# Mamba layer and mixture of experts on eight cores: B of two chunks read from memory, a scaled skip term, a 128-row bias product

## Chip, cores and metric

One Trainium2 chip, 8 cores, one launch. Each core computes one sequence of the batch of 8 (512 tokens by 128 features), with all weights of its own; the cores exchange nothing. The metric is the device time of the slowest core in microseconds (us). Before: 135.01 us, median of 3 runs (134.81 to 135.51).

## What is computed

All in float32. The input of each half is layer-normed, the half's output is layer-normed and added back.

```python
x = x + _layernorm(_L0_attn_ref(_layernorm(x), ...))     # Mamba layer, with its own norm and its own residual
x = x + _layernorm(_L0_ffn_ref(_layernorm(x), ...))      # top-2 of 8 experts

# Mamba: 256 channels d, 16 states n
xi, z  = split(xn @ W_in);  xc = silu(causal_conv4(xi) + conv_b)
dt_lo, Bm, Cm = split(xc @ W_xp, [8, 24])
delta  = softplus(dt_lo @ W_dt + dt_bias);  A = -exp(A_log)
h[t] = h[t-1] * exp(delta[t] * A) + (delta[t] * xc[t]) * Bm[t]     # per channel and state
y[t] = sum_n h[t] * Cm[t] + xc[t] * D_skip                         # the skip term
out  = (y * silu(z)) @ W_out
# experts
w = softmax over the top 2 of (x @ W_router + b_router)
out = sum_e w[e] * (relu(x @ W1[e] + b1[e]) @ W2[e] + b2[e])       # w @ b2 is the output-bias product
```

## The kernel before

The 512 tokens are four chunks (c = 0 to 3) of 128. In the scan, channels lie on the 128 partitions in two halves (NH = 2), tokens along the free axis. The 16 states of a chunk go in 8 pairs (p = 0 to 7), so there are 32 pairs (i = 8c + p). A pair passes five stations:

- **Spread** (TensorE, L840, `spread_b`): two matmuls of a one-hot column against `xd` copy the B row of each state to all 128 partitions, into the last quarter of each half of a PSUM bank `vb` (three banks in turn). `xd` has 88 rows: high and low parts of x_dbl in fp32r, made by VectorE (L1059, L1061, `split_xdbl`).
- **Decay** (ScalarE, L633): four exponentials of 128x127 into `aring`.
- **Drive** (VectorE, L1080, `drive`): `vb = du * B`, 128x512, with `du` = delta * xc from SBUF and B read from `vb` itself. `du` of chunks 1 to 3 is made by GpSimd (L483, `step_input`).
- **Scan** (VectorE, L1094), 128x512 from `aring` (SBUF) and `vb` (PSUM) to `hst` (SBUF); `add_carry` (L1103) first adds what the last chunk carries in, which GpSimd makes in two parts per chunk (L490, `carry`, pairs 0 to 5 and 6 to 7).
- **Product** (GpSimd, L531, `product_of`): `pring = hst * C`, 128x512, C broadcast in SBUF (`cb`) by a DMA from memory; for 14 of 32 pairs GpSimd adds the two states (L536). TensorE then sums by transposing into `ypsum` (L864, `sum_states`), 4 transposes without the add and 2 with it.

The skip term opens the accumulation in `ypsum`: per chunk two fp32 matmuls of `xc` with `diag`, a diagonal matrix of D_skip that GpSimd makes once (L478). In the trace an fp32 matmul leaves two records, a transpose one. VectorE gates the sum (L1109, `gate`), TensorE turns it (L879) and projects it (L887, L889), VectorE and ScalarE norm it (L1013 to L1124), TensorE turns it again (L899) and multiplies by the router (L903). VectorE (L1129 to L1144) and GpSimd (L495 to L514) work out the weights `wr`; TensorE turns them (L907), ScalarE copies them to `wrT` (8 partitions), and `output_biases` (L911) multiplies them by `b2s`, K = 8 rows. Each of 8 experts is 4 matmuls for layer 1 (L927), a relu (L681), 4 matmuls for layer 2 (L943) and an accumulation (L1153).

Each engine runs a fixed order of instructions. The loop over chunk and pair has four steps per pair (32 per chunk); tables give the step at which each part of the chunk one or two behind is done: `PREPARE` for the work of the start, `BEHIND` for the parts between gate and bias product, `LAYER1`, `HIDDEN`, `LAYER2`, `EXPERT` for the experts. On VectorE the order is drive of pair i+1, scan of pair i, carry of pair i+1, then other parts. On GpSimd the other parts stand ahead of a pair's product. At L747 and L751 TensorE runs matmuls on zeros (`keep_busy`).

All transfers named here go through SyncE's queue, in this order: `load_w1(0)`, `store_c(1)`, `load_c(1)`, `load_w1(1)`, `load_w2(0)`, `load_c(2)`, `load_w2(1)`, `load_c(3)`. `store_c` and `load_c` take C through memory and back onto all partitions (1 MB of SBUF per chunk in two halves); each half of W1 and W2 is 1 MB.

Of the kernel before, what the change touches and what calls it, by code (L numbers as in the profile page):

```python
# [5 lines left out]
F32 = mybir.dt.float32  # L6
# [5 lines left out]
P = 128  # L12
# [51 lines left out]
 'act_soft': 10}  # L64
# [126 lines left out]
def mamba_moe_kernel(nc, x, ln_g, ln_b, W_in, conv_w, conv_b, W_xp, W_dt, dt_bias, A_log, D_skip,  # L191
# [21 lines left out]
    FIRST, LAST = 0, NCH - 1  # L213

    ctx = ExitStack()
    with ctx:
# [27 lines left out]
        b2s = sb("b2s", [E, D])  # L244
        brb = sb("brb", [P, E])
        ident = sb("ident", [P, P])
        diag = sb("diag", [P, NH, P])
# [11 lines left out]
        xc = sb("xc", [P, NH, T])  # L259
        gz = sb("gz", [P, NCH, DI])  # L260
        xd = sb("xd", [XR, T], F32R)
# [6 lines left out]
        cb = sb("cb", [P, CBUF, NST, P])  # L268
        aring = sb("aring", [P, RA, 2, NH, P])
# [19 lines left out]
        wrT = sb("wrT", [E, T])  # L289
# [4 lines left out]
        c_dram = nc.dram_tensor("c_dram", [NCH, NST, P], F32, kind="Internal").ap()  # L294

# [24 lines left out]
        diag_made, pad_zeroed, idle_zeroed, ones_made = (sem("diag_made"), sem("pad_zeroed"), sem("idle_zeroed"), sem("ones_made"))  # L320
# [8 lines left out]
        c_stored = sem("c_stored")  # L329
# [52 lines left out]
        def _(sp):  # L382
# [19 lines left out]

            def store_c(g):
# [19 lines left out]
            sp.dma_start(b2s[:, :], b2).then_inc(ffn_loaded, 16)  # L423
            load_w1(0)
            store_c(1)
            load_c(1)
            load_w1(1)
            load_w2(0)
            load_c(2)
            load_w2(1)  # L430
            load_c(3)
# [6 lines left out]
        def _(pool):  # L438
# [36 lines left out]
            def skip_weights():  # L475
                pool.wait_ge(late_copied, 1)
                for h in range(NH):
                    last = pool.tensor_scalar(diag[:, h, :], ident[:, :], late_cols[:, DSC + h:DSC + h + 1], None, ALU.mult)  # L478
                last.then_inc(diag_made, 1)
# [59 lines left out]
            def others(c, s):  # L539
                for k in range(1, NCH):  # L540
                    if STEPS * c + s == STEP_INPUT[k]:
                        step_input(k)
                for k, at in ((c - 2, s + STEPS), (c - 1, s)):
# [6 lines left out]
            skip_weights()  # L550
# [15 lines left out]
        def _(act):  # L566
# [99 lines left out]
            def turn_weights(c):  # L666
                act.wait_ge(wrT_filled, c + 1)
                act.activation(wrT[:, span(c)], work[0:E, 0:P], ACT.Copy).then_inc(wrT_ready, 1)
# [72 lines left out]
        def _(pe):  # L741
# [102 lines left out]
            def skip(c):  # L844

                if c == 0:
                    pe.wait_ge(diag_made, 1)
# [3 lines left out]
                for h in range(NH):  # L851
                    pe.matmul(ypsum[:, h * P:(h + 1) * P], xc[:, h, span(c)], diag[:, h, :], start=(h == 0), stop=False,
                              skip_group_check=True)
# [129 lines left out]
            for c in range(NCH):  # L983
                for p in range(NP):
                    for q in range(4):
                        if q == 0:
                            ahead = NP * c + p + SPREAD_AHEAD
                            if VB <= ahead < NP * NCH:
# [252 lines left out]
```

## Time and profile before

| | |
|---|---|
| median of 3 runs | 135.01 us |
| time of the profiled execution | 134.7 us |
| its span on the slowest core (core 6) | 132.7 us |
| spans of the eight cores | 129.7 to 132.7 us |
| granted TensorE clock, all cores | 0.997 to 1.000 |
| busy: TensorE / VectorE / ScalarE / GpSimd | 115.3 / 91.3 / 98.5 / 76.0 us |

The span runs from the first to the last instruction of the profiled core; the profiled execution's own time is 2.0 us longer. PE is TensorE's matmuls, PEld its weight loads, DVE is VectorE, ACT ScalarE, POOL GpSimd, SP SyncE. "Busy" of TensorE includes modelled ends of matmuls, so the distance between starts, not the length, is what a group costs. A line number is one of the kernel before. Core 6 is meant where no core is named.

### The profile page before, as it was taken

To read this page: it belongs to the slowest core of one execution; us is meant where nothing else is said; L and a number is where in the kernel's file an instruction comes from. 1 tells how busy PE (TensorE), PEld (TensorE's weight loads), DVE (VectorE), ACT (ScalarE), POOL (GpSimd) and SP (SyncE) were. 2 spreads that over 40 slices of the span, in tenths; PEclk is the share of its full clock that TensorE was granted. 3 is DMA by queue.
4 is the path that set the end of the run, shared out by engine and by line. 5 is a ranking of instruction groups with operands and counts; after the bars stand their busy time and mean duration, and the time that the engine had idled before them with its cause. 6 is when DMAs were issued, how large, how long until landed. Compare 5 with 4: busy or idle time off the path is not lost.

```text
span 132.7 us, 2645 instructions; the slowest of 8 cores (129.7 to 132.7 us)
## 1 busy us (share of the span) xinstructions
PE 115.3 (87%) x817; PEld 100.3 (76%) x817; DVE 91.3 (69%) x238; ACT 98.5 (74%) x337; POOL 76.0 (57%) x124
## 2 busy tenths in 40 slices
PE   0517989999896989999999999899999899999980
PEld 0306747575565579999989899899999789999970
DVE  2294578276878869998789999969989524242252
ACT  3367799957897489997869999838999427709831
POOL 4027706976295967999708999972898600530000
PEclk9999999999999999999999999999999999999999
DMA  2650288400498979104500000000000000000001
GB/s 70 114 159 0 58 231 213 179 0 10 82 249 238 328 246 382 64 5 123 193 5 2 2 0 20 0 0 5 0 0 5 20 0 2 0 7 0 0 0 40
DMA packets 6397, 10.12 MB, mean 76 GB/s; under 512 B 1528, under 2 KB 3184, under 8 KB 6384
## 3 DMA queue, kind: packets, MB, share of 16 engines
q1 hardware_dynamic: 5964, 9.83, 25.2%
q10 hardware_dynamic: 420, 0.14, 0.4%
q8 instruction: 6, 0.10, 0.3%
q14 instruction: 7, 0.06, 0.2%
HBM read 9.67 MB, written 0.29 MB: 75 GB/s over the span
## 4 chain that ended last, share of the span: by engine, by line
PE 62%; DVE 14%; issue 8%; ACT 6%; POOL 4%; DMA 4%; SPq 1%; DVEq 0%; POOLq 0%
PE opsum L943 15%; PE hpsum L927 13%; PE ypsum L864 7%; DMA xs<-in_L_attn_x 4%; PE work L747 3%; PE hpsum L778 3%; PE vb L840 3%; PE ypsum L943 3%; PE vb L927 3%; DVE vb L1080 2%; DVE hst L1094 2%; PE work L806 2%; DVE stc L1013 2%; PE work L889 1%; PE opsum L795 1%
## 5 line engine op out<-in xcount | busy, mean ns | idle before, releaser
L531 POOL TENSOR_TENSOR pring<-hst,cb 128x512 f32<-128x512 f32 x32 | 40.8, 1276 | 10.3 <-DMA cb<-c_dram 6.7
L633 ACT ACTIVATE aring<-delta,Amat 128x127 f32<-128x127 f32 x128 | 41.0, 396 | 0.0
L1094 DVE TENSOR_TENSOR_SCAN hst<-aring,vb 128x512 f32<-128x512 f32 x32 | 38.8, 1213 | 1.1 <-ACT aring L633 1.1
L681 ACT ACTIVATE hb<-hpsum,b_cols 128x128 f32<-128x128 f32 x112 | 31.6, 380 | 1.4 <-PE hpsum L927 1.0
L927 PE MATMUL hpsum<-xft,w 128*128 128x128 f32 x224 | 30.3, 280 | 0.0
L943 PE MATMUL opsum<-w,hb 128*128 128x128 f32 x224 | 30.1, 278 | 0.1
L943 PEld LDWEIGHTS opsum<-w,hb 128*128 128x128 f32 x224 | 27.2, 192 | 0.4 <-issue 0.2
L927 PEld LDWEIGHTS hpsum<-xft,w 128*128 128x128 f32 x224 | 27.1, 192 | 0.4
L1080 DVE TENSOR_TENSOR vb<-du,vb 128x512 f32<-128x512 f32 x32 | 21.9, 688 | 4.2 <-PE vb L840 3.7
L1153 DVE SCALAR_TENSOR_TENSOR acc<-opsum,wr,acc 128x128 f32<-128x128 f32 x28 | 9.7, 345 | 10.7 <-PE opsum L943 6.8
L864 PE MATMUL ypsum<-ident,pring 128*128 128x128 f32 x100 | 15.8, 276 | 0.0
L840 PE MATMUL vb<-xd,pick 88*128 88x128 f32 x64 | 14.5, 318 | 1.0 <-DVE hst L1094 1.0
L864 PEld LDWEIGHTS ypsum<-ident,pring 128*128 128x128 f32 x100 | 11.6, 141 | 2.6 <-issue 1.4
L840 PEld LDWEIGHTS vb<-xd,pick 88*128 88x128 f32 x64 | 10.6, 212 | 3.1 <-DVE hst L1094 2.4
L536 POOL TENSOR_TENSOR pring<-pring 128x256 f32<-128x256 f32 x14 | 10.2, 729 | 1.1
L495 POOL TENSOR_SCALAR ex<-lg,mx 128x8 f32<-128x8 f32 x4 | 1.4, 348 | 16.4 <-DVE mx L1132 16.4
L778 PE MATMUL hpsum<-xnT,wconv 128*128 128x384 f32 x16 | 7.7, 622 | 0.0
L573 ACT ACTIVATE rsc<-mvc 128x1 f32<-128x1 f32 x8 | 1.6, 205 | 7.0 <-DVE mvc L1018 7.0
L778 PEld LDWEIGHTS hpsum<-xnT,wconv 128*128 128x128 f32 x16 | 3.7, 252 | 1.8 <-issue 0.9
L465 POOL TENSOR_TENSOR wconv<-win,conv_raw 128x128 f32<-128x128 f32 x8 | 3.8, 514 | 1.7 <-DVE xn L1031 1.7
L681 ACT ACTIVATE hb<-vb,b_cols 128x128 f32<-128x128 f32 x16 | 4.4, 374 | 0.5 <-PE opsum L943 0.5
L747 PE MATMUL work<-idle 128*128 128x512 f32 x10 | 4.7, 602 | 0.0
(139 smaller groups left out, 147.9 us busy)
## 6 DMA issues: line engine op xcount, KB each, us to landing
cb<-c_dram SPq DMA_DIRECT2D x8, 512.0 KB, 6.2
w<-in_L_ffn_W SPq DMA_DIRECT2D x2, 1024.0 KB, 9.9
conv_raw<-in_L_attn_conv_w SPq DMA_DIRECT2D x1, 512.0 KB, 5.0
out_x<-xo SPq DMA_DIRECT2D x4, 64.0 KB, 1.5
xs<-in_L_attn_x SPq DMA_DIRECT2D x1, 192.0 KB, 4.8
win<-in_L_attn_W_in ACTq DMA_DIRECT2D x1, 128.0 KB, 2.7
wz<-in_L_attn_W_in SPq DMA_DIRECT2D x1, 128.0 KB, 4.9
wout<-in_L_attn_W_out SPq DMA_DIRECT2D x1, 128.0 KB
```

The costliest lines, as they stand in the source:

```text
L531: pool.tensor_tensor(pring[:, i % RP, :, :, :], hst[:, 2 * p:2 * p + 2, :, :], cb[:, c % CBUF, 2 * p:2 * p + 2, :].unsqueeze(2).broadcast_ ...
L536: pool.tensor_tensor(pring[:, i % RP, 0, :, :], pring[:, i % RP, 0, :, :], pring[:, i % RP, 1, :, :], ALU.add).then_inc(p_ready, 1)
L633: act.activation(aring[:, i % RA, s, h, 1:P], delta[:, h, c * P + 1:(c + 1) * P], ACT.Exp, scale=Amat[:, h, n:n + 1]).then_inc(exp_done, 1)
L681: last = act.activation(hb[:, i % HID, f, :], hidden_bank(c, e)[:, f * P:(f + 1) * P], ACT.Relu, bias=b1_cols[:, u:u + 1])
L778: last = pe.matmul(hpsum[h][:, 0:REST], wconv[:, k, h * P:(h + 1) * P], xnT[:, k + P:k + T], start=(k == 0), stop=(k == TAPS - 1))
L840: last = pe.matmul(vb[i % VB][:, s, NH - 1, :], pick[:, n:n + 1].broadcast_to([XR, P]), xd[:, span(c)], start=True, stop=True)
L864: last = pe.matmul(ypsum[:, h * P:(h + 1) * P], pring[:, i % RP, s, h, :], ident[:, :], is_transpose=True, start=False, stop=(p == NP - 1 ...
L927: last = pe.matmul(hidden_bank(c, e)[:, f * P:(f + 1) * P], w1[:, e, f * P:(f + 1) * P], xft[:, c, :], start=True, stop=True)
L943: last = pe.matmul(bank[:, 0:D], hb[:, (E * c + e) % HID, f, :], w2[:, e, f, :], start=(f == 0), stop=(f == FC - 1))
L1080: dve.tensor_tensor(v, du[:, :, span(c)].unsqueeze(1).broadcast_to([P, 2, NH, P]), v[:, :, NH - 1, :].unsqueeze(2).broadcast_to([P, 2, NH, ...
L1094: dve.tensor_tensor_scan(hst[:, 2 * p:2 * p + 2, :, :].rearrange("p s h t -> p (s h t)"), aring[:, i % RA, :, :, :].rearrange("p s h t -> ...
L1153: dve.scalar_tensor_tensor(out=acc[:, c, :], in0=expert_bank(c, e)[:, 0:D], scalar=wr[:, c, e:e + 1], in1=acc[:, c, :], op0=ALU.mult, op1= ...
```

## The change

B of chunks 2 and 3 no longer passes through spreads. After x_dbl of chunks 1 to 3, `store_b` writes B of chunks 2 and 3 to memory and `load_b` broadcasts it to `bb` in SBUF, in two halves a chunk (4 DMAs of 512 KB each in SBUF). The drive of these chunks reads B from `bb`. `split_xdbl(1)` converts 128 columns in place of 384. The skip term is scaled by GpSimd into `xcd` (chunk 0 at the start, chunks 1 to 3 in one part at step 27 of chunk 0) and turned by TensorE into `ypsum` with transposes. `b2s` and `wrT` have 128 rows, zeroed by VectorE at the start.

```diff
@@ PREPARE
+ 'pool_skip': 27}
@@ constants and tensors
+    FROM_MEMORY, PARTS = 2, 2
-        b2s = sb("b2s", [E, D])
+        b2s = sb("b2s", [P, D])
-        diag = sb("diag", [P, NH, P])
+        xcd = sb("xcd", [P, NH, T])
-        xd = sb("xd", [XR, T], F32R)
+        xd = sb("xd", [XR, FROM_MEMORY * P], F32R)
+        bb = sb("bb", [P, NCH - FROM_MEMORY, NST, P])
-        wrT = sb("wrT", [E, T])
+        wrT = sb("wrT", [P, T])
+        b_dram = nc.dram_tensor("b_dram", [NCH - FROM_MEMORY, NST, P], F32, kind="Internal").ap()
@@ SyncE
+            def store_b():
+                sp.dma_start(b_dram.rearrange("c n t -> n c t"),
+                             xdc[RANK:RANK + NST, FROM_MEMORY * P:T].rearrange("n (c t) -> n c t", t=P)).then_inc(b_stored, 16)
+
+            def load_b(c):
+                if c == FROM_MEMORY:
+                    sp.wait_ge(b_stored, 16)
+                for part in range(PARTS):
+                    ns = slice(part * NST // PARTS, (part + 1) * NST // PARTS)
+                    sp.dma_start(bb[:, c - FROM_MEMORY, ns, :].rearrange("p n t -> p (n t)"),
+                                 b_dram[c - FROM_MEMORY, ns].rearrange("n t -> (n t)").partition_broadcast(P)
+                                 ).then_inc(b_loaded[c - FROM_MEMORY][part], 16)
...
-            sp.dma_start(b2s[:, :], b2).then_inc(ffn_loaded, 16)
+            sp.wait_ge(bias_zeroed, 1)
+            sp.dma_start(b2s[0:E, :], b2).then_inc(ffn_loaded, 16)
             load_w1(0)
             store_c(1)
             load_c(1)
+            store_b()
             load_w1(1)
             load_w2(0)
+            load_b(2)
             load_c(2)
             load_w2(1)
+            load_b(3)
             load_c(3)
@@ GpSimd
-            def skip_weights():
-                pool.wait_ge(late_copied, 1)
+            def skip_input(g):
+                if g == 0:
+                    pool.wait_ge(late_copied, 1)
+                pool.wait_ge(xc_ready, NH * (g + 1))
                 for h in range(NH):
-                    last = pool.tensor_scalar(diag[:, h, :], ident[:, :], late_cols[:, DSC + h:DSC + h + 1], None, ALU.mult)
-                last.then_inc(diag_made, 1)
+                    last = pool.tensor_scalar(xcd[:, h, group(g)], xc[:, h, group(g)], late_cols[:, DSC + h:DSC + h + 1], None,
+                                              ALU.mult)
+                last.then_inc(skip_scaled, 1)
...
+                if c == 0 and s == PREPARE["pool_skip"]:
+                    skip_input(1)
...
-            skip_weights()
+            skip_input(0)
@@ ScalarE
-                act.activation(wrT[:, span(c)], work[0:E, 0:P], ACT.Copy).then_inc(wrT_ready, 1)
+                if c == 0:
+                    act.wait_ge(route_zeroed, 1)
+                act.activation(wrT[0:E, span(c)], work[0:E, 0:P], ACT.Copy).then_inc(wrT_ready, 1)
@@ TensorE
             def skip(c):
 
+                if c < 2:
+                    pe.wait_ge(skip_scaled, c + 1)
                 if c == 0:
-                    pe.wait_ge(diag_made, 1)
                     pe.wait_ge(xnT_ready, 2)
                 else:
                     pe.wait_ge(gated, c)
                 for h in range(NH):
-                    pe.matmul(ypsum[:, h * P:(h + 1) * P], xc[:, h, span(c)], diag[:, h, :], start=(h == 0), stop=False,
-                              skip_group_check=True)
+                    pe.matmul(ypsum[:, h * P:(h + 1) * P], xcd[:, h, span(c)], ident[:, :], is_transpose=True, start=(h == 0),
+                              stop=False, skip_group_check=True)
...
-                            if VB <= ahead < NP * NCH:
+                            if VB <= ahead < NP * FROM_MEMORY:
                                 spread_b(ahead // NP, ahead % NP)
@@ VectorE
+            dve.memset(b2s[:, :], 0.0).then_inc(bias_zeroed, 1)
+            dve.memset(wrT[:, :], 0.0).then_inc(route_zeroed, 1)
...
             def split_xdbl(g):
-                n = P if g == 0 else REST
+                n = P if g == 0 else (FROM_MEMORY - 1) * P
+                to = span(0) if g == 0 else slice(P, FROM_MEMORY * P)
...
-                dve.tensor_copy(xd[:, group(g)], work[0:XR, 0:n]).then_inc(xd_high, 1)
+                dve.tensor_copy(xd[:, to], work[0:XR, 0:n]).then_inc(xd_high, 1)
...
             def drive(c, p):
...
-                dve.wait_ge(b_filled, i + 1)
                 v = vb[i % VB][:, :, :, :]
+                if c < FROM_MEMORY:
+                    dve.wait_ge(b_filled, i + 1)
+                    b = v[:, :, NH - 1, :]
+                else:
+                    if p % (NP // PARTS) == 0:
+                        dve.wait_ge(b_loaded[c - FROM_MEMORY][p // (NP // PARTS)], 16)
+                    dve.wait_ge(scan_done, i - VB + 1)
+                    b = bb[:, c - FROM_MEMORY, 2 * p:2 * p + 2, :]
                 dve.tensor_tensor(v, du[:, :, span(c)].unsqueeze(1).broadcast_to([P, 2, NH, P]),
-                                  v[:, :, NH - 1, :].unsqueeze(2).broadcast_to([P, 2, NH, P]), ALU.mult).then_inc(drive_done, 1)
+                                  b.unsqueeze(2).broadcast_to([P, 2, NH, P]), ALU.mult).then_inc(drive_done, 1)
```

## Rows read from the trace of the kernel before

**Rows 1.** Page: shares of the chain that ended last, by engine.
```profile
PE 62%; DVE 14%; issue 8%; ACT 6%; POOL 4%; DMA 4%; SPq 1%; DVEq 0%; POOLq 0%
```
**Rows 2.** Busy time in four stretches, with granted clock, DMA share, GB/s.
```profile
52.30:61.40 9.10, 9.10 (x79) 8.64 (x77) 8.92 (x18) 9.10 (x36) 8.84 (x12) 1.00 0.16 58
73.30:84.40 11.10, 11.02 (x95) 10.76 (x95) 10.48 (x21) 10.64 (x41) 10.39 (x14) 1.00 0.02 7
95.70:105.00 9.30, 9.20 (x79) 8.82 (x79) 7.87 (x15) 8.44 (x32) 8.62 (x10) 1.00 0.03 9
105.00:129.00 24.00, 23.04 (x198) 22.02 (x196) 8.22 (x34) 13.04 (x51) 2.92 (x10) 1.00 0.00 1
```
**Rows 3.** Groups of instructions by line and shape.
```profile
L531 POOL TENSOR_TENSOR pring<-hst,cb 128x512 f32<-128x512 f32 x32 | 40.8, 1276 | 10.3 <-DMA cb<-c_dram 6.7 <-DVE hst L1094 1.9 <-PE ypsum L864 1.4
...
L478 POOL TENSOR_SCALAR diag<-ident,late_cols 128x128 f32<-128x128 f32 x2 | 1.4, 691 | 0.0
```
**Rows 4.** TensorE's timeline of chunk 3: start, length, line, instruction.
```profile
97.01 0.48 PE L911 MATMUL work<-b2s,wrT 8*128 8x128 f32 x2
97.43 1.16 PE L927 MATMUL hpsum<-xft,w 128*128 128x128 f32 x8
98.42 0.60 PE L864 MATMUL ypsum<-ident,pring 128*128 128x128 f32 x4
98.78 0.42 PE L840 MATMUL vb<-xd,pick 88*128 88x128 f32 x2
...
99.97 0.60 PE L864 MATMUL ypsum<-ident,pring 128*128 128x128 f32 x4
...
101.31 1.06 PE L943 MATMUL opsum<-w,hb 128*128 128x128 f32 x8
```
**Rows 5.** The chain that ended last: start, length, piece.
```profile
21.03 0.85 PE ypsum L852 x4
```
**Rows 6.** GpSimd's timeline around the end of chunk 0.
```profile
34.64 0.72 POOL L483 TENSOR_TENSOR du<-delta,xc 128x256 f32<-128x256 f32 x1 [1.45 <-ACT delta L620]
36.45 0.27 POOL L490 TENSOR_TENSOR carried<-a_first,hst 128x24 f32<-128x24 f32 x1 [1.10 <-ACT a_first L640]
...
38.09 1.28 POOL L531 TENSOR_TENSOR pring<-hst,cb 128x512 f32<-128x512 f32 x1
```
**Rows 7.** Core 1: a product; xf and first du (ns min/median/max, starts).
```profile
45.32 1.27 POOL L531 TENSOR_TENSOR pring<-hst,cb 128x512 f32<-128x512 f32 x1
...
L1124 DVE TENSOR_SCALAR xf<-x,mvc,rsc x4: 346/346/836, 45.8 to 110.9; 128x128 f32<-128x128 f32 x4
...
L1068 DVE TENSOR_TENSOR du<-delta,xc x2: 399/502/606, 13.8 to 14.1; 128x128 f32<-128x128 f32 x2
```
**Rows 8.** Core 6: VectorE's xo beside a product; all drives (ns min/median/max).
```profile
79.74 0.34 DVE L1169 SCALAR_TENSOR_TENSOR xo<-acc,rso,x 128x128 f32<-128x128 f32 x1
...
79.85 1.37 POOL L531 TENSOR_TENSOR pring<-hst,cb 128x512 f32<-128x512 f32 x1
...
L1080 DVE TENSOR_TENSOR vb<-du,vb x32: 674/685/719, 14.9 to 100.4; 128x512 f32<-128x512 f32 x32
```
**Rows 9.** Core 6, timelines: first drive of chunk 2; third of chunk 3.
```profile
57.17 0.70 DVE L1080 TENSOR_TENSOR vb<-du,vb 128x512 f32<-128x512 f32 x1
...
84.76 0.69 DVE L1080 TENSOR_TENSOR vb<-du,vb 128x512 f32<-128x512 f32 x1
85.36 1.21 DVE L1094 TENSOR_TENSOR_SCAN hst<-aring,vb 128x512 f32<-128x512 f32 x1
...
57.03 1.27 POOL L531 TENSOR_TENSOR pring<-hst,cb 128x512 f32<-128x512 f32 x1
...
84.49 1.28 POOL L531 TENSOR_TENSOR pring<-hst,cb 128x512 f32<-128x512 f32 x1
```
**Rows 10.** DMA issues of C (us to landing); fifth expert's layer 2, chunk 0.
```profile
cb<-c_dram SPq DMA_DIRECT2D x8, 512.0 KB, 6.2
...
62.83 1.06 PE L943 MATMUL opsum<-w,hb 128*128 128x128 f32 x8
```

More of the change, by code:

```diff
@@ L63 @@
  'pe_dt': 21,
- 'act_soft': 10}
+ 'act_soft': 10,
+ 'pool_skip': 27}
 LEAD = {0: 7, 1: 3, 2: 2, 3: 1}
@@ L319, in mamba_moe_kernel @@
                                                         sem("w_folded"), sem("wxp_made"))
-        diag_made, pad_zeroed, idle_zeroed, ones_made = (sem("diag_made"), sem("pad_zeroed"), sem("idle_zeroed"), sem("ones_made"))
+        skip_scaled, pad_zeroed, idle_zeroed, ones_made = (sem("skip_scaled"), sem("pad_zeroed"), sem("idle_zeroed"), sem("ones_made"))
+        bias_zeroed, route_zeroed = sem("bias_zeroed"), sem("route_zeroed")
         norm, rs_ready, xn_ready, xh_ready = sem("norm"), sem("rs_ready"), sem("xn_ready"), sem("xh_ready")
@@ L328, in mamba_moe_kernel @@
         dt_filled, delta_ready, du_ready = sem("dt_filled"), sem("delta_ready"), sem("du_ready")
-        c_stored = sem("c_stored")
+        c_stored, b_stored = sem("c_stored"), sem("b_stored")
+        b_loaded = [[sem(f"b_loaded{c}{part}") for part in range(PARTS)] for c in range(FROM_MEMORY, NCH)]
         c_loaded = [sem(f"c_loaded{k}") for k in range(CBUF)]
@@ L1058, in split_xdbl @@
                     dve.wait_ge(xdc_ready, g + 1)
-                dve.tensor_copy(xd[:, group(g)], work[0:XR, 0:n]).then_inc(xd_high, 1)
+                dve.tensor_copy(xd[:, to], work[0:XR, 0:n]).then_inc(xd_high, 1)
                 dve.wait_ge(xd_high, g + 1)
-                dve.tensor_tensor(xd[LOW_ROW:XR, group(g)], work[LOW_ROW:XR, 0:n],
-                                  xd[LOW_ROW:XR, group(g)].bitcast(F32), ALU.subtract).then_inc(xd_ready, 1)
+                dve.tensor_tensor(xd[LOW_ROW:XR, to], work[LOW_ROW:XR, 0:n], xd[LOW_ROW:XR, to].bitcast(F32), ALU.subtract
+                                  ).then_inc(xd_ready, 1)
             def first_step_input():
```

## The prediction

> **What bounds the kernel.** I read the chain that ended last first: 62% of it is TensorE and 14% VectorE [rows 1]. That asks for less work on TensorE, which is what the spreads, the skip term and the bias product offer. But the chain names one releaser at each step, so I looked at the busy time of all engines in the stretches that end with a gate [rows 2]. Here the reader is to see that up to the gates of chunks 1, 2 and 3 GpSimd is as full as TensorE: 8.84 of 9.10 us, 10.39 of 11.10 and 8.62 of 9.30, VectorE hardly less in the first two. Only after 105 us does TensorE stand alone (23.04 of 24.00, GpSimd 2.92). Between each gate and the turn of the routing weights the work runs through VectorE, ScalarE and GpSimd one after the other. So a microsecond less on TensorE is a microsecond less in the time only behind the last gate, and anything that lengthens GpSimd or VectorE before it is paid.
>
> **Spreads.** 16 of 32 go. With a spread between them, 4 transposes and one expert's 8 records take 99.97 - 98.42 = 1.55 us; without one 101.31 - 99.97 = 1.34 [rows 4]. So a spread costs 0.21, 16 of them 3.4 us of TensorE. The last one goes ahead of the gate of chunk 3; none is in the stretch that TensorE bounds alone. They lie beside full GpSimd stretches or ahead of waits for the norm and the routing. I count 0 on the path.
>
> **Skip term.** Two records per chunk in place of four. In chunk 0 the four stand on the chain with 0.85 us [rows 5]; half is 0.4, and it stays on the way to x_dbl and the step sizes: -0.4. The later ones save 0.2 each ahead of a wait: 0.
>
> **The scaled input.** GpSimd makes two 128x384 tensor_scalars at step 27 of chunk 0, behind the first `du` and ahead of the carry. The trace has 128x128 at 0.69 [rows 3]: three times that is 4.1 us for both. The lower end is the pace of a product, 1.276 / 512 an element with its start included [rows 3]: 384 of them are 0.96, 1.9 for both. In between lies 0.69 for the first 128 elements and that pace for the other 256, 0.69 + 0.64 = 1.33 each: I take 2.7, as a long instruction pays its start once. Cover: GpSimd now waits 1.1 for the first decays between 35.36 and 36.45 [rows 6]; the wait of 1.45 before `du` lies ahead and covers nothing. Left are 1.6 us. Queued behind are the carry (VectorE's carry addition of chunk 1 waits for it), and the products of pairs 6 and 7, the last of which now starts at 38.09 and lets the gate of chunk 0 go. So +1.6, net of the skip term +1.2 (bounds +0.4 and +2.6). The scaling of chunk 0 costs what the diagonal did. VectorE's shorter split of x_dbl saves time ahead of its wait for `du`: 0.
>
> **The drive reads two operands from SBUF.** This is the large term. Before, B came from PSUM, only `du` from SBUF, and all 32 drives took 0.67 to 0.72 us, whatever GpSimd did [rows 8]. After it both operands are in SBUF, like those of `xo` (L1169) and of the first `du` (L1068). When `xo` starts at 79.74, a product that starts at 79.85 takes 1.37 in place of 1.27 [rows 3, 8]; the same 0.1 is on all eight cores. The other way round, on core 1 a product runs from 45.32 to 46.59, and the tensor_scalar `xf` that begins at 45.8 takes 0.84 in place of 0.35, so it ends just behind the product [rows 7]; its other three, with GpSimd idle, take 0.35. L1068, a tensor_tensor with two SBUF inputs, takes 0.40 once and 0.61 the other time for the same shape, beside GpSimd's folding of the weights [rows 7]. So such an instruction and one of GpSimd that reads SBUF exclude each other, and the later waits.
>
> Price for one drive: VectorE waits for the rest of GpSimd's instruction (0 to 1.27). GpSimd's next one waits for the drive: at least the 0.1 that `xo` with a quarter of the elements costs it, at most the 0.60 between the starts of a drive and the scan behind it [rows 9]. 384 more elements at the drive's pace (0.60 / 512 at most) add 0.4 to that 0.1: I take 0.5.
> The Trainium skill (SBUF — State Buffer, "Who interferes with whom") says that a VectorE instruction with two SBUF inputs contends with a GpSimd instruction that reads SBUF, whoever is first holds the interface for its whole instruction, and the other fully blocks. Taken to the letter this makes GpSimd's loss 0.6 rather than 0.5, and the sum about 1 us larger; the `xo` row, with 0.1 for an instruction of 0.34, speaks for the smaller price.
>
> The 16 drives, in order:
> - Two ahead of the gate of chunk 1. The first starts at 57.17, the product at 57.03 [rows 9]; it waits 1.1, and the last scan of chunk 1, on which GpSimd's carry and last product wait, comes 1.1 later. GpSimd's loss of 0.5 for the first hides in that; the second costs it 0.5. With a further 0.1 on VectorE's side the gate is +1.7.
> - The one behind that gate meets a product as well, and the scan behind it stands ahead of the norm's statistics. Between 0 and 1.0; I take +0.4, as VectorE has a little idle there.
> - Two (the fifth and the thirteenth, one in each routing) fall among GpSimd's small routing instructions; each holds one of them up: +0.4 each, +0.8. Two more (the fourth and the twelfth) find GpSimd idle: 0.
> - Five ahead of the gate of chunk 2, in a stretch in which GpSimd is free for 0.71 of 11.10 [rows 2]. 5 x 0.5 = 2.5. The free time is mostly waiting for scans, which come later too, so it absorbs little: +2.4 (at least 1.8).
> - One behind the gate of chunk 2: the drive at 84.76, the product since 84.49 to 85.77 [rows 9]: VectorE waits 1.0, then the scan and the statistics: +0.9.
> - Three ahead of the gate of chunk 3: 1.5 less the free 0.68 [rows 2]: +0.8.
> Sum of this part: 1.7 + 0.4 + 0.8 + 2.4 + 0.9 + 0.8 = 7.0.
>
> **The bias product.** From its start at 97.01 to the transposes at 98.42 there are its two records and one expert's eight, 1.41 us; ten records at the pace of the rows without a spread (1.34 / 12 = 0.11) take 1.12 [rows 4]. With 128 rows like its neighbours it should keep that pace. Saving between 0 and 0.4, I take 0.3, and only the last of the four lies where TensorE is alone: -0.3.
>
> **Transfers.** SyncE issues five more, 2 MB into SBUF. The second half of W2 comes behind B of chunk 2. Now the transfers are done early in the first stretch (DMA share 0.16 of 9.10 us, 1.5 us [rows 2]), so by about 54; one transfer of C's 512 KB lands 6.2 after its issue in the median [rows 10], and taking that long for the two more side by side puts it at about 60. Its first user is at 62.83 [rows 10] and moves later by all that is counted above. B of chunk 3 has 20 us. The wait for the zeroed `b2s` and the two memsets fall in the start, where VectorE waits for x. All 0.
>
> **Sum.** 1.2 + 7.0 - 0.3 = +7.9 on the profiled execution's 134.7: 142.6 us. That execution is 0.3 under the median of 135.01, inside what runs differ by.
>
> **Rivals.**
> - *The exclusion is weaker than priced:* VectorE's waits hide or are short, and only GpSimd's 0.5 for each of the ten drives ahead of the three gates is paid, less what it is free there: 5.0 - 0.26 - 0.71 - 0.68 = 3.3, so 1.2 + 3.3 - 0.3 = +4.2, 138.9. For it: the two L1068 differ by only 0.2, the waiting that is seen for a tensor_tensor. Against: 0.49 of waiting for `xf`, up to the product's very end [rows 7].
> - *No exclusion for an instruction that writes PSUM:* then remain +1.2 for the scaled input, -0.3 for the last bias product, and some 0.6 where TensorE and VectorE are a bit late before the last two gates: +0.3, 135.0. For it: no row has two SBUF inputs and a PSUM output. Against: what collides is the reading.
> - *Faster, TensorE as the bound:* every record taken from TensorE counts, since it is busy for 98% or more of the three stretches [rows 2]. 3.4 for spreads, 0.4 + 3 x 0.2 for skips, 4 x 0.3 for bias products are 5.6, less the 1.6 for scaling: -4.0, 130.7. It decides where GpSimd would have room before the gates; the 0.26, 0.71 and 0.68 us that it is free speak against it, and so does the exclusion.
> - *The second half of W2 late:* if it lands after 64, each us is paid, perhaps +2 on top.
>
> **Chances.** Exclusion as priced 0.72 (139.5 to 145.5), weaker 0.13, none 0.08, TensorE as the bound 0.04, transfers late 0.03. About 0.5% (0.7 us) is what a measurement of this kernel can tell from no change. Faster: the TensorE case and a little of the case without exclusion, 0.05. Same: most of the latter, 0.06. Slower: 0.89. The range has to take in the weaker exclusion, and at the top the long scaling (+1.4) with 0.6 for 0.5 on the drives (+1): 138.0 to 145.5.
>
> **What the profile after would show.** Right: drives of chunks 2 and 3 with a mean well over 0.69 (I expect 1.0 to 1.4) while those of chunks 0 and 1 stay at 0.69; products beside them over 1.27, up to 1.8; TensorE's busy share down, with waits for GpSimd's products and for the gates; GpSimd's scaling 1.2 to 1.4 each and the gate of chunk 0 later by about 1.2. Wrong: drives at 0.69 throughout beside products at 1.27 (no exclusion), or scaling hidden in a longer wait for the first decays.

## The result, and the profile after

The changed kernel takes 141.24 us (median, 140.22 to 141.38) against 134.91 for the kernel before in the same comparison: a ratio of 1.045, 95% interval 1.039 to 1.051, so 6.3 us slower. The forecast was +7.9. Ratios leave out executions in which one die was disturbed, medians do not, so the two can differ a little; durations in us below are differences of medians, with the kernel before run on the same chip.

The page of the changed kernel (slowest core: core 1, span 139.0; 132.7 before) gives each engine's busy time, share and instructions, and the shares of the chain. It has less work on TensorE and more on GpSimd, and the chain that ended last has moved off TensorE: 44% in place of 62% [rows 1], GpSimd 13% in place of 4%.

```profile
PE 114.2 (82%) x777; PEld 96.6 (69%) x777; DVE 94.6 (68%) x240; ACT 98.2 (71%) x337; POOL 83.9 (60%) x126
...
PE 44%; DVE 17%; POOL 13%; issue 10%; ACT 10%; DMA 3%; SPq 1%; DVEq 0%; POOLq 0%
```

The groups by line and shape (busy us, mean ns) of the same page follow. The drive is L1121, the product L557 (1276 before [rows 3]), the addition L562 (729 before):

```profile
L557 POOL TENSOR_TENSOR pring<-hst,cb 128x512 f32<-128x512 f32 x32 | 42.3, 1326 | 8.3 <-DMA cb<-c_dram 4.7
...
L1121 DVE TENSOR_TENSOR vb<-du,vb 128x512 f32<-128x512 f32 x16 | 10.9, 687 | 4.4 <-PE vb L870 3.5
L1121 DVE TENSOR_TENSOR vb<-du,bb 128x512 f32<-128x512 f32 x16 | 13.4, 836 | 0.0
L562 POOL TENSOR_TENSOR pring<-pring 128x256 f32<-128x256 f32 x14 | 11.6, 826 | 1.1
```

The same instruction, the same shape: 687 ns where B lies in PSUM, 836 where it lies in SBUF; over 16 drives VectorE loses 2.4 us. It is not the place of the operand by itself: where GpSimd is idle a drive from SBUF takes no longer than one from PSUM, as VectorE's timeline on core 1 shows.

```profile
69.78 0.69 DVE L1121 TENSOR_TENSOR vb<-du,bb 128x512 f32<-128x512 f32 x1
```

GpSimd's own instructions, which were not touched, are longer too: 0.05 for each of 32 products is 1.6 us, 0.1 for each of 14 additions 1.4. The timelines of both engines on core 1 (start, length) show how. First GpSimd, then VectorE:

```profile
58.73 1.71 POOL L557 TENSOR_TENSOR pring<-hst,cb 128x512 f32<-128x512 f32 x1
60.51 0.73 POOL L562 TENSOR_TENSOR pring<-pring 128x256 f32<-128x256 f32 x1
61.20 0.66 POOL L516 TENSOR_TENSOR carried<-a_first,hst 128x8 f32<-128x8 f32 x1
...
72.64 0.79 POOL L523 TENSOR_SCALAR room<-mx 128x1 f32<-128x1 f32 x1
...
76.29 1.34 POOL L495 TENSOR_SCALAR xh<-xs,mv,rs 128x128 f32<-128x128 f32 x1
```

```profile
58.58 0.74 DVE L1121 TENSOR_TENSOR vb<-du,bb 128x512 f32<-128x512 f32 x1
...
60.67 1.13 DVE L1121 TENSOR_TENSOR vb<-du,bb 128x512 f32<-128x512 f32 x1
...
72.58 0.69 DVE L1121 TENSOR_TENSOR vb<-du,bb 128x512 f32<-128x512 f32 x1
...
76.25 0.72 DVE L1121 TENSOR_TENSOR vb<-du,bb 128x512 f32<-128x512 f32 x1
```

Where the drive starts first (58.58, 72.58, 76.25) GpSimd's instruction is 0.44 to 0.54 longer: the product 1.71 for 1.27, `room`, a single column, 0.79 where it took 0.32 one chunk earlier, `xh` 1.34 for 0.80. Where an addition started first (60.51 to 61.24), the drive of 60.67 takes 1.13, to 61.80, and the carry behind the addition, begun beside this drive, takes 0.66, to 61.86; its like at 86.81, with no drive beside it, takes 0.20.

Most drives begin while a GpSimd instruction runs, wait for its rest and hold up the next one. Behind gate 2 on cores 0, 3, 5, 6 and 7 the rest is 1.0 us of a product's 1.27; VectorE's and GpSimd's timelines on core 6:

```profile
88.81 1.55 DVE L1121 TENSOR_TENSOR vb<-du,bb 128x512 f32<-128x512 f32 x1
```

```profile
88.54 1.27 POOL L557 TENSOR_TENSOR pring<-hst,cb 128x512 f32<-128x512 f32 x1
89.89 1.06 POOL L562 TENSOR_TENSOR pring<-pring 128x256 f32<-128x256 f32 x1
```

Because the engines run fixed orders, the starts of the four gates (L1109 before, L1150 after) are good milestones: they cut the span into stretches. From VectorE's timelines (us):

| start of gate | c = 0 | 1 | 2 | 3 | end of span |
|---|---|---|---|---|---|
| before, core 6 | 40.11 | 61.91 | 84.42 | 105.83 | 132.7 |
| after, core 6 | 41.55 | 63.88 | 88.47 | 111.89 | 138.2 |
| after, core 1 | 40.79 | 64.42 | 89.83 | 112.76 | 139.0 |

As lengths of stretches, core 6: 21.8 becomes 22.3, 22.5 becomes 24.6, 21.4 becomes 23.4, and the last 26.9 becomes 26.3. The loss is in the stretches with the 16 drives; the last one, TensorE's alone, is shorter. Gate 0 itself varies by 2.7 us over the cores of the kernel before, so for what happens ahead of it I take the mean over the cores: the aggregation behind gate 0 (L1018, L1051 after) starts at 41.9 before (40.3 to 43.0) and at 43.4 after (42.0 to 44.4), +1.5.

### The profile page after: what moved, and what is told of

Same layout as the page of the kernel before. It is cut to its first block, busy times and chain, and to the rows that moved or that the text cites. A ratio compares the mean times of both kernels' runs of the same rounds, so it can differ in the third digit from the quotient of the medians.

```text
span 139.0 us, 2579 instructions; the slowest of 8 cores (135.7 to 139.0 us)
## 1 busy us (share of the span) xinstructions
PE 114.2 (82%) x777; PEld 96.6 (69%) x777; DVE 94.6 (68%) x240; ACT 98.2 (71%) x337; POOL 83.9 (60%) x126
## 4 chain that ended last, share of the span: by engine, by line
PE 44%; DVE 17%; POOL 13%; issue 10%; ACT 10%; DMA 3%; SPq 1%; DVEq 0%; POOLq 0%
PE opsum L974 9%; PE hpsum L958 7%; POOL pring L557 5%; DVE vb L1121 4%; PE ypsum L895 4%; DVE hst L1135 4%; PE hpsum L781 4%; PE hpsum L808 3%; ACT aring L661 3%; DMA xs<-in_L_attn_x 3%; PE ypsum L974 3%; PE vb L958 3%; ACT hb L711 2%; PE work L836 2%; POOL pring L562 1%
## 5 line engine op out<-in xcount | busy, mean ns | idle before, releaser
L557 POOL TENSOR_TENSOR pring<-hst,cb 128x512 f32<-128x512 f32 x32 | 42.3, 1326 | 8.3 <-DMA cb<-c_dram 4.7
L958 PEld LDWEIGHTS hpsum<-xft,w 128*128 128x128 f32 x224 | 27.7, 195 | 0.5 <-ACT hb L711 0.5
L895 PE MATMUL ypsum<-ident,pring 128*128 128x128 f32 x100 | 16.7, 283 | 6.0 <-POOL pring L562 3.2
L1121 DVE TENSOR_TENSOR vb<-du,vb 128x512 f32<-128x512 f32 x16 | 10.9, 687 | 4.4 <-PE vb L870 3.5
L1121 DVE TENSOR_TENSOR vb<-du,bb 128x512 f32<-128x512 f32 x16 | 13.4, 836 | 0.0
L562 POOL TENSOR_TENSOR pring<-pring 128x256 f32<-128x256 f32 x14 | 11.6, 826 | 1.1
L870 PE MATMUL vb<-xd,pick 88*128 88x128 f32 x32 | 7.8, 345 | 0.5 <-DVE hst L1135 0.5
L870 PEld LDWEIGHTS vb<-xd,pick 88*128 88x128 f32 x32 | 5.8, 232 | 2.5 <-DVE hst L1135 1.8
L684 ACT ACTIVATE yg<-work 128x256 f32<-128x256 f32 x4 | 1.5, 384 | 7.7 <-PE work L910 7.7
L781 PE MATMUL hpsum<-idle 128*128 128x512 f32 x8 | 5.4, 810 | 0.0
```

The costliest lines, as they stand in the source:

```text
L557: pool.tensor_tensor(pring[:, i % RP, :, :, :], hst[:, 2 * p:2 * p + 2, :, :], cb[:, c % CBUF, 2 * p:2 * p + 2, :].unsqueeze(2).broadcast_ ...
L562: pool.tensor_tensor(pring[:, i % RP, 0, :, :], pring[:, i % RP, 0, :, :], pring[:, i % RP, 1, :, :], ALU.add).then_inc(p_ready, 1)
L781: pe.matmul(hpsum[1][:, :], idle[:, 0:P], idle[:, :], start=True, stop=True)
L870: last = pe.matmul(vb[i % VB][:, s, NH - 1, :], pick[:, n:n + 1].broadcast_to([XR, P]), xd[:, span(c)], start=True, stop=True)
L895: last = pe.matmul(ypsum[:, h * P:(h + 1) * P], pring[:, i % RP, s, h, :], ident[:, :], is_transpose=True, start=False, stop=(p == NP - 1 ...
L958: last = pe.matmul(hidden_bank(c, e)[:, f * P:(f + 1) * P], w1[:, e, f * P:(f + 1) * P], xft[:, c, :], start=True, stop=True)
```

## The experiments

The theory: VectorE with two SBUF inputs and GpSimd reading SBUF exclude each other. Rivals: the loss is that of the transfers or of GpSimd's scaling; TensorE is the bound and the spreads count. The kernel before took 134.62 beside experiments 1 to 4, 134.51 beside 5 to 8, 134.9 beside 9 to 12.

**1. The collision alone.**

```diff
+        bz = sb("bz", [P, 2, P])
...
+            dve.memset(bz[:, :, :], 0.0).then_inc(bz_made, 1)
...
+                b = bz[:, :, :] if c >= 2 else v[:, :, NH - 1, :]
...
-                                  v[:, :, NH - 1, :].unsqueeze(2).broadcast_to([P, 2, NH, P]), ALU.mult).then_inc(drive_done, 1)
+                                  b.unsqueeze(2).broadcast_to([P, 2, NH, P]), ALU.mult).then_inc(drive_done, 1)
```

> The kernel before with one change: the drives of chunks 2 and 3 read B from a small zeroed SBUF tensor in place of their PSUM bank, so B is left out of these chunks and their outputs. All spreads, matmuls and transfers stay. Theory (VectorE with two SBUF inputs and GpSimd's SBUF reads exclude each other): slower by about 5 us (4 to 7), the 16 drives with a mean over 0.80 us, products beside them up to 1.7. Rival (no exclusion, the loss of the change comes from its transfers and the scaled skip input): within 0.5 us of before, drives at 0.69.

Measured: 141.19, ratio 1.048 (1.045 to 1.051): +6.6. One operand's place, nothing else, costs about what the whole change costs. The stretches between the gates take 23.0, 24.6 and 23.5 on core 6, where the kernel before takes 21.8, 22.5 and 21.4: 5.3 us, and 23.0 to 23.1 in the first one on all eight cores. About another 1.0 lies ahead of gate 0 (mean of the cores 40.0, before 39.0), where no drive reads `bz` yet; what it comes from is open. The groups by line and shape of this kernel:

```profile
L533 POOL TENSOR_TENSOR pring<-hst,cb 128x512 f32<-128x512 f32 x32 | 42.4, 1329 | 11.6 <-DMA cb<-c_dram 5.1 <-DVE hst L1100 3.7 <-PE ypsum L866 2.8
...
L1086 DVE TENSOR_TENSOR vb<-du,bz 128x512 f32<-128x512 f32 x16 | 14.2, 888 | 0.1
...
L1086 DVE TENSOR_TENSOR vb<-du,vb 128x512 f32<-128x512 f32 x16 | 10.9, 686 | 3.6 <-PE vb L842 3.5
```

888 ns from SBUF, 686 from PSUM, in one kernel.

**2. The change without the collision.**

```diff
-                    b = bb[:, c - FROM_MEMORY, 2 * p:2 * p + 2, :]
+                    b = v[:, :, NH - 1, :]
```

> The change with one part altered: the drives of chunks 2 and 3 read what is left in their own PSUM bank in place of the B in SBUF, so B is left out of these chunks. No spreads for them, all transfers, scaling and the 128-row product stay. Theory: the exclusion is gone and with it 5 us or more, 135.0 to 136.0 in all (before 134.9), GpSimd's scaling being what is left. Rival (TensorE is the bound, so the spreads taken away count once the exclusion is gone): 131 to 133.

Measured: 135.88, ratio 1.0083 (1.0060 to 1.0105): +1.3. So 5.0 us of the change's 6.3 go with the operand's place, and rather more with the exclusion, as one collision is left in this kernel: on all eight cores `xo` of chunk 1 (VectorE, two SBUF inputs, like the drives) meets a product and waits for the whole of it, and the stretch to gate 3 takes 22.2 in place of the 21.1 of experiment 5's core 0. VectorE's and GpSimd's timelines on core 7:

```profile
104.07 1.44 DVE L1210 SCALAR_TENSOR_TENSOR xo<-acc,rso,x 128x128 f32<-128x128 f32 x1
```

```profile
102.83 2.53 POOL L557 TENSOR_TENSOR pring<-hst,cb 128x512 f32<-128x512 f32 x2
```

The expectation put all that is left down to GpSimd's scaling; this 1.1 is not. All 32 drives are at the pace of before, and so are the products, as this kernel's groups by line and shape show:

```profile
L557 POOL TENSOR_TENSOR pring<-hst,cb 128x512 f32<-128x512 f32 x32 | 40.6, 1271 | 9.2 <-DMA cb<-c_dram 6.4 <-PE ypsum L895 1.3 <-DVE hst L1135 1.3
L1121 DVE TENSOR_TENSOR vb<-du,vb 128x512 f32<-128x512 f32 x32 | 21.9, 687 | 4.1 <-PE vb L870 3.2 <-POOL du L509 0.8
```

**3. B from memory alone**, skip term and bias product as before (the diff is against the changed kernel).

```diff
-        b2s = sb("b2s", [P, D])
+        b2s = sb("b2s", [E, D])
-        xcd = sb("xcd", [P, NH, T])
+        diag = sb("diag", [P, NH, P])
-        wrT = sb("wrT", [P, T])
+        wrT = sb("wrT", [E, T])
...
-            skip_input(0)
+            skip_weights()
```

> Only B of chunks 2 and 3 from memory; skip term and bias product as before. Theory: nearly all of the loss is here, +5 to +6 against before, 140 to 141. Rival (the scaled input on GpSimd is the main cost): +2 or less.

Measured: 140.0, ratio 1.036 (1.032 to 1.041): +5.4. The theory's size.

**4. The other two parts alone**, spreads and drives as before (the diff is against the kernel before).

```diff
-        b2s = sb("b2s", [E, D])
+        b2s = sb("b2s", [P, D])
-        diag = sb("diag", [P, NH, P])
+        xcd = sb("xcd", [P, NH, T])
-        wrT = sb("wrT", [E, T])
+        wrT = sb("wrT", [P, T])
...
-            skip_weights()
+            skip_input(0)
```

> Only the scaled skip term and the 128-row bias product; all spreads stay, the drive as before. Theory: +1.3 for the scaling of chunks 1 to 3 (2.47 on GpSimd), -0.4 in it already counted for chunk 0, -0.6 for the bias product: +0.3 to +1.0 against before. Rival (TensorE's records count everywhere): -1 to -2.

Measured: 135.25, ratio 1.0047 (1.0017 to 1.0076): +0.6. Together with 3 this gives 6.0 of the change's 6.3.

**5. The bias product alone** (against the kernel before).

```diff
-        b2s = sb("b2s", [E, D])
+        b2s = sb("b2s", [P, D])
-        wrT = sb("wrT", [E, T])
+        wrT = sb("wrT", [P, T])
```

> Only the bias product over 128 rows. Theory: counts where TensorE is alone, behind the last gate, 0.3 to 0.6 less than before, 134.0 to 134.4; the stretch from the last gate to the end 0.4 to 0.6 shorter. Rival (all four count): -1.2. Rival (rows are no matter): 0.

Measured: 134.37 against 134.51, ratio 0.9926 (0.988 to 0.997), so by the ratio about 1.0 us faster, somewhat more than forecast; its executions reach from 132.5 to 134.9. The stretches are clearer. Behind the last gate it takes 26.3 us on core 0 where the kernel before takes 26.8: -0.5 to -0.6. TensorE's timeline on core 1 of the changed kernel, with the two records of the product and what follows:

```profile
101.95 1.12 PE L974 MATMUL opsum<-w,hb 128*128 128x128 f32 x8
102.91 0.39 PE L942 MATMUL work<-b2s,wrT 128*128 128x128 f32 x2
103.13 1.06 PE L958 MATMUL hpsum<-xft,w 128*128 128x128 f32 x8
104.02 0.60 PE L895 MATMUL ypsum<-ident,pring 128*128 128x128 f32 x4
```

From the product's start to the transposes it is 1.11 us where it was 1.41 [rows 4]: the full 0.3 that was counted. The other 0.3 lies ahead of it: on core 0 the product starts 14.0 behind the last gate where it started 14.3, and 0.2 of that is there at the turn of `xf` (5.45 for 5.62). Why `xf` is sooner stays open.

One reason for the spread is seen between the cores. The stretch ahead of the last gate takes 21.1 us on core 0 and 22.2 on core 1. VectorE's timeline on core 0:

```profile
102.03 0.35 DVE L1175 SCALAR_TENSOR_TENSOR xo<-acc,rso,x 128x128 f32<-128x128 f32 x1
```

On core 1, VectorE's timeline:

```profile
100.28 1.46 DVE L1175 SCALAR_TENSOR_TENSOR xo<-acc,rso,x 128x128 f32<-128x128 f32 x1
101.66 0.34 DVE L1159 SCALAR_TENSOR_TENSOR acc<-opsum,wr,acc 128x128 f32<-128x128 f32 x1
```

GpSimd's:

```profile
99.01 2.57 POOL L533 TENSOR_TENSOR pring<-hst,cb 128x512 f32<-128x512 f32 x2
```

And TensorE's, with the idle time ahead of the instruction and what ended it:

```profile
102.14 1.13 PE L947 MATMUL opsum<-w,hb 128*128 128x128 f32 x8 [1.13 <-DVE acc L1159]
```

The second of the two products begins half way through 2.57 us from 99.01, at about 100.3, and `xo` at 100.28: a tie. On core 1 the product has it, so `xo` waits for the whole product (1.46), `acc` comes 1.1 later and TensorE waits 1.13 for it. On core 0 `xo` has it and takes 0.35; there the two products take 2.70 in place of 2.57, the 0.1 of [rows 8].

**6. Bias product, and the skip term of chunk 0 alone.** The scaling of chunks 1 to 3 is left out of the edit; they use `diag` as before.

```diff
+            skip_first()
             skip_weights()
...
                 for h in range(NH):
+                    if c == 0:
+                        pe.matmul(ypsum[:, h * P:(h + 1) * P], xcd[:, h, :], ident[:, :], is_transpose=True, start=(h == 0),
+                                  stop=False, skip_group_check=True)
```

> The bias product over 128 rows, and the skip term scaled and turned for chunk 0 alone, where GpSimd is idle until C has landed; chunks 1 to 3 keep the diagonal, which GpSimd makes behind it. Theory: the -0.4 of chunk 0 without the 2.5 of GpSimd's scaling, and the bias product's -0.5: -0.9, about 133.7. Rival (the chain's 0.4 at the start is lost in a later wait): same as the bias product alone.

Measured: 133.95, ratio 0.9965 (0.9940 to 0.9990): faster than before by 0.35%, less than forecast, and not to be told from the bias product alone (their intervals overlap). The 0.4 at the start is not shown as a gain of its own. In the profiled execution, the slowest of all with 135.41, `xo` waits for a product here too on cores 1 and 3, whose last stretch before the gate takes 22.2 in place of 21.1.

**7. The scaled skip term alone** (against the kernel before).

```diff
-        diag = sb("diag", [P, NH, P])
+        xcd = sb("xcd", [P, NH, T])
...
+                if c == 0 and s == PREPARE["pool_skip"]:
+                    skip_input(1)
```

> Only the scaled skip term as in the change. Theory: scaling 2.5 less the 1.1 in which GpSimd waits anyway, less 0.4 for chunk 0: +1.0, 135.6. Rival (hidden): -0.4.

Measured: 136.23, ratio 1.0141 (1.0110 to 1.0173): +1.7, 0.7 more than forecast. The aggregation behind gate 0 starts 1.5 later in the mean of the cores, as in the changed kernel. The scaling itself is as counted, 2.47 for both; GpSimd's timeline on core 1 of the changed kernel, to be read against [rows 6]:

```profile
34.01 0.72 POOL L509 TENSOR_TENSOR du<-delta,xc 128x256 f32<-128x256 f32 x1 [1.45 <-DVE hst L1135]
34.71 2.47 POOL L503 TENSOR_SCALAR xcd<-xc,late_cols 128x384 f32<-128x384 f32 x2
37.15 0.27 POOL L516 TENSOR_TENSOR carried<-a_first,hst 128x24 f32<-128x24 f32 x1
...
38.77 1.27 POOL L557 TENSOR_TENSOR pring<-hst,cb 128x512 f32<-128x512 f32 x1
```

The wait of 1.10 ahead of the carry [rows 6] is gone, as counted. What was not counted is TensorE's clock. On core 7 the stretch from gate 0 to gate 1 takes 22.8, on core 5 21.6. Core 7 in windows (busy PE, PEld, DVE, ACT, POOL, then granted clock, DMA):

```profile
38.00:40.00 2.00, 1.07 (x9) 0.81 (x8) 1.19 (x2) 1.97 (x8) 2.00 (x4) 1.00 1.06 138
40.00:42.00 2.00, 1.11 (x8) 0.76 (x8) 1.43 (x3) 0.54 (x3) 1.84 (x3) 1.00 0.90 240
42.00:44.00 2.00, 1.88 (x8) 1.40 (x9) 1.51 (x6) 1.04 (x4) 1.83 (x2) 0.68 1.01 372
44.00:46.00 2.00, 2.00 (x4) 0.86 (x3) 1.97 (x5) 0.49 (x2) 1.25 (x3) 0.50 1.00 351
```

Waiting for the late products, TensorE is busy for 1.07 and 1.11 of 2.00 us; then the clock is at 0.50, which is 1.2 GHz, and the matmuls on zeros, which stand in the order ahead of the turn of `xf`, take their time: six of them 4.30 us on core 7, 2.74 on core 5 of the same execution. TensorE's timeline on core 7:

```profile
42.99 4.30 PE L757 MATMUL hpsum<-idle 128*128 128x512 f32 x6
```

And on core 5:

```profile
43.32 2.74 PE L757 MATMUL hpsum<-idle 128*128 128x512 f32 x6
```

**8. Half of the drives** (against the changed kernel).

```diff
-    FROM_MEMORY, PARTS = 2, 2
+    FROM_MEMORY, PARTS = 3, 2
-            load_b(2)
```

> The change with B from memory for chunk 3 alone (8 drives in place of 16, 8 spreads more, 1 MB less loaded). Theory: the loss follows the drives that lie ahead of a gate beside GpSimd's work. Left are 2 ahead of the gate of chunk 2, one behind it, and those of chunk 3: +2.5 to +3.5 against before, 137.1 to 138.1. Rival (a fixed cost of the transfers or of the missing work on TensorE): as slow as the change, 141.

Measured: 138.64, ratio 1.032 (1.028 to 1.036): +4.1, more than forecast. Part of the excess is TensorE's clock: on six cores it falls and the first stretch takes 22.7 to 22.8, on cores 4 and 6 it does not and takes 21.5; the slowest, core 0, has a span of 136.6, core 4 134.0. On core 4, with no fall of the clock, the stretches are 21.5, 23.7, 23.4, 26.2. So chunk 3's drives cost all of the 2.0 ahead of gate 3 and 1.2 of the 2.1 ahead of gate 2, where its first two lie; chunk 2's cost the rest. The eight average 1019 ns, the sixteen of the change 836: a drive waits longer where its order falls badly, not in proportion to the number.

**9. More matmuls on zeros for the clock**: experiment 7 with four more at steps 31, 33 and 34 of the loop, while the end of chunk 0 is waited for (table of `keep_busy`).

```diff
+ 31: 2,
+ 33: 1,
+ 34: 1,
```

> The scaled skip term alone, with four more matmuls on zeros on TensorE in the steps in which it waits for GpSimd's late products of chunk 0. Of the skip term alone the gate of chunk 0 is about 1.3 later on all cores, and on the two cores whose granted clock fell to 1.2 GHz at 42 to 46 us the stretch to the next gate is 1.3 longer. Theory: the fall comes from TensorE idling ahead of it; with more work there no core shows it, and the slowest core is 1 us sooner than with the skip term alone, 135.2. Rival (the fall has nothing to do with it): as slow, 136.2.

Measured: 138.34, ratio 1.025 (1.021 to 1.029). No core's granted clock is under 0.998 in any of its four executions, where 26 of the 48 cores in the six executions of experiment 7 show 0.987, and the stretch to gate 1 is 21.5 to 21.6 on all eight, as forecast; but gate 0 stands at 41.3 to 43.7 on the cores, against 39.1 to 41.2 without them: 2 us, more than the 1.3 that they save, so the time misses both forecasts (135.2 and 136.2). With TensorE's idle time filled the fall is gone, which fits the idle time as the cause, though the four matmuls also shift what follows; filling it this way costs more than the fall.

**10 and 11. GpSimd's additions moved to TensorE**, with and without B from memory.

```diff
- 2: [1, 1, 0, 1, 0, 1, 1, 0],
- 3: [1, 1, 0, 0, 1, 0, 0, 0]}
+ 2: [0, 0, 0, 0, 0, 0, 0, 0],
+ 3: [0, 0, 0, 0, 0, 0, 0, 0]}
```

> B of chunks 2 and 3 from memory as in the change, the bias product over 128 rows, the skip term of chunk 0 alone turned, and none of GpSimd's additions of two states in chunks 2 and 3 (8 of 0.73 each): TensorE turns both states instead, 16 transposes more. Theory: GpSimd gets back 5.8 us for the 16 drives, so most of the loss is gone: 134.0 to 136.0. Rival (VectorE's own waits set the pace): 138 or more.

> The same with the spreads kept and B read from PSUM. Theory: GpSimd was one of three full engines, TensorE another; 16 transposes more on it (1.8 us, of which some count): 134.0 to 135.5. Rival (GpSimd alone set the pace ahead of the gates): 132.

Measured: 139.79, ratio 1.036 (1.033 to 1.039), with B from memory; 134.38, ratio 0.9953 (0.9930 to 0.9975), with spreads. Both have the bias product and chunk 0's skip term of experiment 6. Taking eight additions of 0.73, 5.8 us of work, from GpSimd wins back 0.5 at most (+4.9 here, +5.4 in experiment 3, which has neither the bias product nor the skip term of chunk 0). The groups by line and shape of experiment 10, products and drives:

```profile
L561 POOL TENSOR_TENSOR pring<-hst,cb 128x512 f32<-128x512 f32 x32 | 41.5, 1301 | 13.1 <-DVE hst L1143 8.4 <-DMA cb<-c_dram 3.1 <-PE ypsum L903 1.5
...
L1129 DVE TENSOR_TENSOR vb<-du,bb 128x512 f32<-128x512 f32 x16 | 17.0, 1062 | 0.0
```

GpSimd now waits 8.4 us for scans, and a drive takes 1062 ns: the loss has moved to VectorE, which waits for whole products where it had met shorter additions; on core 3, the slowest, one drive waits for the rest of a product and all of the next (2.11 us). My theory for 10, that GpSimd's lost time was what counted, falls; the rival, VectorE's waits, stands. The exclusion can be paid by either engine.

**12. Transfers without collision, without the other parts**: experiment 3 with the operand of experiment 2.

```diff
-                    b = bb[:, c - FROM_MEMORY, 2 * p:2 * p + 2, :]
+                    b = v[:, :, NH - 1, :]
```

> B of chunks 2 and 3 loaded from memory as in the change and no spreads for them, but the drives read what is left in their PSUM bank, so B is left out of these chunks; skip term and bias product as before. Theory: neither the transfers nor the 16 spreads count: within 0.5 of before. Rival (spreads count once nothing collides): -2 or more. Rival (transfers cost): +1.

Measured: 135.5 against 134.9, ratio 1.0023 (0.9992 to 1.0053): no difference that can be told. The 2 MB of transfers cost nothing that is seen, and 16 spreads fewer on TensorE give little: the stretches on core 0 take 21.8, 22.3 and 21.2 where the kernel before takes 21.6, 22.5 and 21.3. On cores 4, 5 and 6 `xo` of chunk 1 waits for a product as in experiment 2 (1.44 to 1.46), and the stretch to gate 3 takes 22.4 to 22.5.

## The forecast against the runs, step by step

- **The mechanism** held as it was put: two SBUF operands beside GpSimd's SBUF reads exclude each other, for a tensor_tensor and with a PSUM output too, for which no row of before existed. Experiments 1 and 2 show it from both sides (+6.6 with it alone, 5.0 back without it). Two of the 16 drives meet nothing of GpSimd's, as forecast, and take 0.69. The rival without exclusion (135.0) would have all drives at that pace, and experiments 1, 3 and 8 have not; without the collisions of the drives experiment 2 measures 135.9, 1.1 of it for `xo`; that of TensorE as the bound falls with experiment 12.
- **GpSimd's loss** was taken as 0.5 per collision; behind a drive that came first it is 0.44 to 0.54.
- **Two drives ahead of gate 1**: forecast +1.7, measured 22.3 - 21.8 = +0.5 on core 6. This is the step that failed most. I took the order of the first drive and its product from the trace of before, where the product is 0.14 us ahead [rows 9]. There the drive waits 0.11 for its own spread, which the change takes away (the bias product alone turns the order too, experiment 5). So the order is turned round, on all eight cores: on core 1 the drive starts at 58.58 and the product at 58.73, so the product paid 0.44 and the drive nothing of the 1.1. Experiment 1 keeps the spreads, and with them the order: there the product is 0.12 ahead on all eight cores, the drive waits for it, and this stretch costs 23.0 - 21.8 = +1.2 on core 6, 1.4 against the 21.6 of cores 0, 2 and 7 of the kernel before. So for the order that was assumed the price of 1.7 was near, 0.3 to 0.5 too high. VectorE's and GpSimd's timelines on core 2 of experiment 1:

```profile
56.99 1.71 DVE L1086 TENSOR_TENSOR vb<-du,bz 128x512 f32<-128x512 f32 x1
```

```profile
56.87 1.27 POOL L533 TENSOR_TENSOR pring<-hst,cb 128x512 f32<-128x512 f32 x1
```

- **The drives from gate 1 to gate 2, those in the routing among them**: forecast 0.4 + 0.4 + 2.4 = 3.2, measured 24.6 - 22.5 = 2.1. Which of the three terms is too large was not taken apart.
- **The stretch to gate 3**: forecast 0.9 + 0.4 + 0.8 = 2.1, measured 23.4 - 21.4 = 2.0. The sum is right, in part by luck. The drive behind gate 2 waits as priced (1.55 at 88.81 on core 6), but `xo` of chunk 1, which the forecast left out, waits as well (0.99 for 0.33, on all cores); on cores 1, 2 and 4, where that drive does not wait (0.72 on core 1), the stretch takes 22.8 to 22.9.
- **How the loss is shared**: I expected drives of 1.0 to 1.4. The sixteen take 689 to 1130 ns on core 1, 770 in the median, with a mean of 836; on core 6 the drive at 88.81 brings the mean to 888. Most meet only the end of an instruction of GpSimd's. By the groups of core 1 VectorE pays 2.4 and GpSimd 3.0, besides what its small instructions lose.
- **Scaling**: 2.47 for both, forecast 2.7. Gate 0 is 1.5 later in the mean, forecast +1.2 net; it was not traced what the saved skip records gave.
- **Bias product**: forecast -0.3 behind the last gate, measured -0.6.
- **Spreads and transfers**: put at 0; experiment 12 shows no difference.
- **Not seen at all**: TensorE's granted clock. On three cores of eight (1, 2 and 4) its mean over the span is 0.973 or 0.974, on the others 0.993 or 0.994. On core 1 it falls to 1.2 GHz behind waits of TensorE, and lies under full speed again ahead of gate 2. The stretches to gates 1 and 2 take 23.6 and 25.4 on core 1, 22.3 and 24.6 on core 6. Core 1 of the changed kernel in windows (columns as in experiment 7):

```profile
44.00:46.00 2.00, 2.00 (x4) 0.94 (x3) 1.97 (x5) 0.66 (x3) 1.30 (x3) 0.50 0.75 255
80.00:90.00 10.00, 7.82 (x55) 6.99 (x54) 7.88 (x16) 7.50 (x30) 9.74 (x12) 0.87 0.02 7
```

On core 6 the sum runs 1.4 + 0.5 + 2.1 + 2.0 - 0.6 = 5.5 (138.2 - 132.7, with rounding) where it was 1.2 + 1.7 + 3.2 + 2.1 - 0.3 = 7.9. So the drives were counted 2.4 too high, the scaling 0.2 too low and the bias product 0.3 too small. Core 1, with the clock's fall, ends 0.8 behind core 6, and that makes the 6.3.

GpSimd and not only VectorE is a holder and a waiter: a drive that begins beside a running instruction ends behind it (1.13 at 60.67, `xo` 1.46 in experiment 5), and a drive that came first costs GpSimd 0.44 to 0.54. From GpSimd's start to the end of the drive it is 0.59 for the product of 58.73, 0.63 for `room` and 0.68 for `xh`, so each loses some 0.15 less than that. The `xo` row of before fits too: 0.23 from the start of the product at 79.85 to the end of `xo`, 0.10 lost [rows 8]. So GpSimd's loss does not grow with the elements, as the forecast's 0.1 + 0.4 had it, but with what is left of VectorE's instruction when GpSimd's begins. The Trainium skill (SBUF — State Buffer, "Who interferes with whom") says that whoever is first holds the shared interface for its whole instruction and the other fully blocks. By that rule the sum would have been 1 us larger; the trace agrees for the waiting VectorE, and on GpSimd's side shows a little less.

## What to carry to other kernels

Before an operand is moved from PSUM to SBUF to spare TensorE, look whether the VectorE instruction that reads it will then have two SBUF inputs, and what GpSimd does at that moment; a kernel with both engines full pays on one of them. A busy share of 98% on TensorE did not make it the bound ahead of the gates; all engines side by side, stretch by stretch, showed that. When two instructions start within a fraction of a microsecond of each other, price both orders, as any change may turn them round.

## What was unexpected in the hardware

- A tie between `xo` and a product, within some 0.02 us, decides about 1.1 us ahead of the last gate. In the traces of all fourteen kernels the product goes through and `xo` waits where the product starts up to 0.047 us behind `xo`, and `xo` goes through where it starts 0.050 or more behind. It costs on some cores of experiments 4, 5, 6 and 12 and on all eight of experiment 2; in the kernel before the product is 0.16 behind on every core and never wins. Moving `xo` to a step where GpSimd is idle was not tried.
- The granted clock fell on some cores and not on others of the same run after the same waits: core 5 of experiment 7 runs the same order as core 7, half a microsecond later, with TensorE busy for 1.08 and 1.12 of 2.00 us at the same place (38.46 to 42.46), and kept its clock. What decides between them stays open.
- Half the colliding drives cost more than half of what all cost between the gates (experiment 8, 1.2 + 2.0 on core 4, against 0.5 + 2.1 + 2.0 for the change on core 6), and a lighter GpSimd made each collision longer for VectorE (1062 ns against 836, experiment 10).
